# Two layers of graph attention: the second step's transposes at the turn's end, the biases behind h0, one normalization behind h1, other banks in turn 2

### What is the reference?

```python
def attention(h, mask, w_qkv, heads):            # per graph, all in float32
    q, k, v = split(h @ w_qkv)
    scores = einsum('bihd,bjhd->bhij', q, k) * 64 ** -0.5
    scores = where(mask, scores, very_negative)
    return einsum('bhij,bjhd->bihd', softmax(scores), v)

h = maximum(layernorm(x), 0)
h = layernorm(h) * gamma + beta                  # layer 0 alone
x = x + attention(h, adj | eye, w0, 8) @ wo0 + bias0
h = maximum(layernorm(x), 0)
x = x + attention(h, adj, w1, 4) @ wo1 + bias1
```

### What does the change do?

On PE and ACT, the transposes of step S + 1 and their copies move from ahead of the next graph's `qk0` jobs 1, 2, 3 and the job `qk0` 0 to behind them. `turned_behind` and `step_of` adjust the counts that are waited for. On POOL, the two additions of biases wait for h0 of graph n + 2, and the normalization of head 1 of step S + 1 stands behind the wait for h1; on DVE the reciprocal for it stands behind the moments. In turn 2 some jobs take other banks and one normalization of DVE stands later.

```diff
     JOBS = {   # (step, bank, graph relative to the turn)
 ...
         ("v0", 1): (1, 1, 0), ("turn0", 0): (1, 3, 1), ("qk1", 0): (1, 4, -1), ("out1", 0): (1, 0, -3),
         ("qk1", 1): (1, 1, -1), ("qk0", 1): (0, 1, 0), ("qk0", 2): (0, 2, 0), ("qk0", 3): (0, 4, 0),
         ("qk0", 0): (1, 0, 1),
     }
 ...
-                   (2, ("qk1", 0)): 3, (2, ("qk1", 1)): 0}
+                   (2, ("qk1", 0)): 3, (2, ("qk1", 1)): 0, (3, ("qk0", 1)): 0, (3, ("qk0", 2)): 1, (3, ("qk0", 3)): 0}
     def step_of(j, n):
-        return 0 if j == ("turn0", 0) and n < NEW else JOBS[j][0]
+        if j[0] == "turn0" and n < NEW:
+            return 0
+        return -1 if j in (("qk0", 2), ("qk0", 3)) and n > NEW else JOBS[j][0]
+    def turned_behind(n):
+        return (n, ("qk0", 0)) if NEW <= n < G - 1 else (n, ("qk1", 1))
@@ POOL, turns 3 to 31
+                pool.wait_ge(h0_written, clamp(n + 2))
                 add_bias1(n - 2)
                 add_bias0(n - 1)
                 for h in range(HEADS):
                     normalize(S, h)
                 normalize(S + 1, 0)
+                scale1(n - 1)
+                pool.wait_ge(h1_written, n)
                 normalize(S + 1, 1)
-                scale1(n - 1)
-                pool.wait_ge(h1_written, n)
                 normalize(S + 1, 2)
@@ ACT, turns 3 to 31
                 job(n, ("qk1", 1))
-                for h in range(HEADS):
-                    copy_turned(S + 1, h)
                 job(n + 1, ("qk0", 1))
                 job(n + 1, ("qk0", 2))
                 job(n + 1, ("qk0", 3))
                 job(n, ("qk0", 0))
+                for h in range(HEADS):
+                    copy_turned(S + 1, h)
@@ DVE, turn 2
-            norm0_apply(4)
             job(2, ("qk1", 0))
             job(2, ("qk1", 1))
+            norm0_apply(4)
@@ DVE, turns 3 to 31
-                invert(S + 1, 1)
                 job(n, ("out0", 0))
                 norm1_moments(n)
+                invert(S + 1, 1)
@@ PE, turn_probs
                         if OWN + h < BANKS:
-                            pe.wait_ge(job_drained[OWN + h], bank_jobs_at(OWN + h, n, ("qk1", 1)))
+                            pe.wait_ge(job_drained[OWN + h], bank_jobs_at(OWN + h, *turned_behind(n)))
@@ PE, turns 3 to 31
                 job(n, ("out1", 0))
                 job(n, ("qk1", 1))
-                turn_probs(S + 1)
                 job(n + 1, ("qk0", 1))
                 job(n + 1, ("qk0", 2))
                 job(n + 1, ("qk0", 3))
                 job(n, ("qk0", 0))
+                turn_probs(S + 1)
```

More of the change, by code:

```diff
@@ L527, in _ @@
                 normalize(S + 1, 0)
-                normalize(S + 1, 1)
                 scale1(n - 1)
                 pool.wait_ge(h1_written, n)
+                normalize(S + 1, 1)
                 normalize(S + 1, 2)
```

### What did one profiled run look like?

How to read it: one execution, slowest core, us unless ns; L and a number is a source line. 1 busy time by engine, 2 the same in 40 slices (tenths; PEclk the granted TensorE clock), 3 DMA queues, 4 the chain that set the end, 5 groups by cost and what they waited for, 6 DMA issues and landing times.

```text
span 1112.5 us, 28750 instructions
## 1 busy us (share of the span) xinstructions
PE 1088.2 (98%) x9912; PEld 980.0 (88%) x9912; DVE 872.8 (78%) x3046; ACT 823.6 (74%) x2379; POOL 570.8 (51%) x656
## 2 busy tenths in 40 slices
PE   8999999999999999999999999999999999999998
PEld 8898899888898888988889988889888898888987
DVE  7887877888777887778887778877788777888655
ACT  6787678786777777687767778677877768776775
POOL 5764445554464644556444555445564445544353
PEclk9999999999999999999999999999999999999999
DMA  5010110011100011100111001110001110010000
GB/s 178 23 37 15 35 32 25 13 35 34 32 25 23 25 35 35 32 14 25 34 35 32 25 15 33 34 32 28 20 25 35 35 32 22 17 35 25 21 13 30
DMA packets 47774, 34.88 MB, mean 31 GB/s; under 512 B 19472, under 2 KB 46864, under 8 KB 47632
## 3 DMA queue, kind: packets, MB, share of 16 engines
q1 hardware_dynamic: 47344, 33.04, 10.0%
q10 hardware_dynamic: 288, 0.00, 0.0%
HBM read 24.64 MB, written 8.39 MB: 30 GB/s over the span
## 4 chain that ended last, share of the span: by engine, by line
PE 60%; DVE 19%; POOL 8%; ACT 6%; issue 6%; DMA 0%; POOLq 0%; DVEq 0%; ACTq 0%
PE jobs L1288 20%; PE head L1253 12%; PE jobs L1204 9%; PE head L1280 7%; DVE h L856 6%; POOL probs L412 5%; PE head L1288 5%; DVE probs L798 5%; PE head L1204 5%; DVE qk_lo L882 3%; PE head L1369 3%; ACT probs L571 3%; POOL ln_scale L422 2%; ACT qk_hi L612 2%; DVE shift L798 2%
## 5 line engine op out<-in xcount | busy, mean ns | idle before, releaser
L412 POOL TENSOR_TENSOR probs<-probs,inverse 128x512 f32<-128x512 f32 x384 | 406.4, 1088 | 307.4 <-DVE inverse L809 279.5
L571 ACT ACTIVATE probs<-probs,shift 128x256 f32<-128x256 f32 x768 | 380.0, 497 | 70.9 <-DVE shift L798 70.9
L798 DVE CUSTOM_DVE_ANT_0 probs<-head,mask 128x256 f32<-128x256 f32 x768 | 271.8, 419 | 7.5 <-PE head L1253 7.2
L580 ACT ACTIVATE probsT<-head 128x512 f32<-128x512 f32 x384 | 197.1, 605 | 1.9 <-PE head L1280 1.8
L1280 PE MATMUL head<-identity,probs 128*128 128x128 f32 x1536 | 179.2, 273 | 1.5 <-DVE qk_lo L886 1.2
L1280 PEld LDWEIGHTS head<-identity,probs 128*128 128x128 f32 x1536 | 169.3, 141 | 2.2 <-issue 1.6
L571 ACT ACTIVATION_READ_ACCUMULATOR probs<-probs,shift 128x1 f32 x768 | 144.7, 188 | 0.0
L1253 PE MATMUL head<-qk_hi 64*128 64x256 f32 x768 | 120.6, 297 | 12.5 <-DVE qk_lo L882 12.4
L1204 PE MATMUL jobs<-probsT,values 128*64 128x256 f32 x1008 | 114.5, 379 | 0.0
L1253 PE MATMUL head<-qk_lo,qk_hi 64*128 64x256 f32 x768 | 114.4, 279 | 0.0
L1253 PE MATMUL head<-qk_hi,qk_lo 64*128 64x256 f32 x768 | 114.2, 279 | 0.0
(11 more groups left out here) (134 smaller groups left out, 2829.0 us busy)
## 6 DMA issues: line engine op xcount, KB each, us to landing
x_in<-in_x SPq DMA_DIRECT2D x32, 256.0 KB, 2.8
x_again<-in_x SPq DMA_DIRECT2D x32, 256.0 KB, 2.7
out_x<-y SPq DMA_DIRECT2D x31, 256.0 KB, 2.2
adj<-in_adj SPq DMA_DIRECT2D x64, 64.0 KB, 2.5
weights<-in_w SPq DMA_DIRECT2D x8, 128.0 KB, 3.4
weights<-in_w SPq DMA_DIRECT2D x1, 768.0 KB, 7.8
weights<-in_w SPq DMA_DIRECT2D x1, 512.0 KB, 5.1
weights<-in_wo SPq DMA_DIRECT2D x1, 512.0 KB, 6.3
```

The source lines that it names most:

```text
L412: pool.tensor_tensor(head, head, inverse[:, S % 2, h, :].unsqueeze(2).to_broadcast([P, T, N]), ALU.mult).then_inc(probs_written, 1)
L571: last = act.activation(head, head, ACT.Exp, bias=shift[:, S % 2, h, t:t + 1], scale=-1.0, accum_out=sums[:, S % 2, h, t:t + 1])
L580: act.activation(probsT[:, S % 2, h, :, :], head_bank[h][:, :].rearrange("p (t n) -> p t n", t=T), ACT.Copy).then_inc(probsT_written, 1)
L798: last = dve.tensor_tensor_reduce(out=probs[:, k, h, t, :], in0=head_bank[h][:, t * N:(t + 1) * N], in1=mask[:, t, :], scale=-SCALE, scala ...
```

### How long did it take before?

| what | value |
|---|---|
| time, median of 3 runs | 1114.44 us (1114.41 to 1114.59) |
| the profiled execution's own time | 1114.22 us |
| its span in the profile | 1112.5 us |
| PE busy | 1088.2 us (98%) |
| DVE busy | 872.8 us (78%) |
| ACT busy | 823.6 us (74%) |
| POOL busy | 570.8 us (51%) |
| granted TensorE clock | full in every slice |

### Faster or slower?

Change in run time: +2.2%.

The changed kernel takes 1138.70 us (median of 4 runs, 1138.40 to 1138.84), against 1114.43 us before (1114.37 to 1114.59). The ratio is 1.0217, with a 95% interval of 1.0199 to 1.0235: 24.3 us slower. The profiled span grew from 1112.5 to 1137.0 us.

A forecast was written before the change was run, and what follows sets the result against it. PE, busy 98% of the span, was taken to bound the kernel; 1114.4 us plus 46 for the bank 1 stall minus 18 for the closed gap gave about 1143 us, range 1136 to 1150.

The forecast's parts named there:

- The stall: Between `qk1` 1 and `qk0` 1, both on bank 1: PE waits for the drain, 1.5 to 1.7 us per turn, 43 to 48 us.
- PE's gap ahead of each turn's first scores: Last job to first scores: 0.65 us lost per turn; with 24 transposes between, it should close, gaining 18 us in 28 turns.
- the earlier h0: DVE's h0 without POOL's additions in its way: shortens DVE's work but not the bank 1 drain chain; no size given.
- The change at h1: POOL's normalization behind h1: no term in the sum; an earlier h1 appears only in the way to a not slower time.
- Turn 2's other banks: Jobs of turn 2 in other banks: may give a microsecond, once.
- The copies of the transposes: ACT's copies, about 0.5 us per head: stay ahead of the scores that need their banks, so no cost.
- the removal of all of PE's idle time: Earlier h0, h1 and closed gap save 24 us: still 1133 us, or about 1096 without bank 1 stall; not slower: 0.01 faster, 0.01 within 0.2%.

### Why was the prediction right, and where its reasons were not?

The main cause of the measured outcome: the change sets the second layer's job `qk1` 1 and the next graph's `qk0` 1, which fill the same PSUM bank, back to back. PE stands still while ACT and DVE drain that bank. The changed kernel's trace has this wait 28 times with 1.5 us each, 42.1 us in all, where the trace before has none. From one start of a matmul to the next 1.67 us are lost each time, 47 us in 28 turns. With the transposes put back between the two jobs and all else left as changed, the kernel took 1093.7 us in place of 1138.7 us: the move costs 45.0 us. The rest of the change gains 20.7 us, and the difference is the 24.3 us measured.

- **The stall was seen, and sized at 1.5 to 1.7 us in 28 turns (43 to 48 us).** Measured were 1.67 us, 47 us. It could be read from the rows before: the end of ACT's and DVE's drain against the start of the work that had covered it. This carried the forecast of 1143 us (1136 to 1150).

- **PE's gap ahead of each turn's first scores, 0.65 us per turn or 18 us in all, was to close because the transposes would stand between the last job and the scores.** It closed, and was worth less: 0.50 us per turn or 14 us, since the one turn that the forecast read was longer than most (0.77 against 0.70 us) and 0.21 us, not 0.12, pass there without a wait. This was the step whose reason failed. The forecast gave the earlier h0 no part in closing the gap. The transposes need the bank of the same job (`qk0` 2) as the scores, so they can't cover its drain: with the move alone the kernel took 1186.3 us, with a new wait of 31.9 us ahead of the transposes. What sets the drain is DVE's queue, where h0 stands ahead of it and took 2.58 us beside POOL's additions. With nothing but those additions made to wait for h0, h0 took 0.73 us, PE's wait fell from 12.4 to 0.5 us, and the time from 1114.4 to 1104.6 us. In the changed kernel the stall on bank 1 gives DVE a further 1.67 us for this drain; without that stall even the fast h0 was not enough (see below).

- **The change at h1 was priced at nothing.** The forecast counted no gain for the normalization that moved behind h1. POOL's scale for h1 had stood behind a normalization of about 1.04 us, and PE's weight loads waited 11.2 us over the span for h1. With that order alone changed the kernel took 1104.8 us, 9.6 us less. The list of PE's waits shows 0.9 us for it, because the wait stands on the weight loads, which are a list of their own.

- **Small terms.** Turn 2's other banks were to give a microsecond, once. Up to turn 3 the changed kernel gains 1.6 us, of which 0.8 us are there as well with POOL's additions alone made to wait for h0. The rest, about 0.8 us, would be turn 2's; no run has it alone. From the first transpose to the scores PE needs 0.17 us more than from the first transpose to a job (2.71 against 2.54 us), and from the last job to the transposes 0.09 us less than from the last job to the scores (0.12 against 0.21 us, without waits). The forecast counted neither; together they are 2 us in 28 turns. The copies of the transposes stay ahead of the scores, as said: PE's list has no wait for them.

- **The sum.** 47 and 2 us, less 14, 9 and 1.6 us, make 24.4 us; measured were 24.3. The forecast's 28.6 us came near partly by luck: it missed a gain of 9 us at h1, and counted 4 us too much for the closed gap, and the two offset each other in part.

- **A wait can hide another.** With only the banks of the two jobs made different, the changed order took 1121.7 us, 17 us less and not 47: PE then waited 1.23 us per turn ahead of the transposes, for the drain behind h0 in DVE's queue. With h0 behind those drains as well it took 1088.3 us, 26.6 us faster than the kernel before, with the transposes still in their new place. So the order of the change was not the loss, but its order with these banks and this queue of DVE. With the old order and all else as changed (1093.7 us), DVE has the turn's last drain still to do when the scores start. It masks the first score 1.35 us after its start in place of 1.16, and h1 is late for that; the new order covers this drain.

- **The most that could be gained.** As a way to a time that isn't slower the forecast weighed the removal of all of PE's idle time, 24 us, and held that without any stall on bank 1 the kernel would get to about 1096 us. Without that stall alone it took 1121.7 us, and with the second wait gone as well 1088.3 us, more than 24 us below the start: PE's busy time, 1088 us of 1112.5, is modelled and no floor (1079.7 us in that run).

### What carries over to other kernels?

Before moving a stretch of work, write down which drain it covers now, and look whether the two jobs that become neighbours share a buffer; the price is the drain's length in the trace (here 1.7 us per turn), once for each turn. When a gap is to be closed by putting work into it, check that this work doesn't wait for the same signal. Read the waits of the weight loads as well as those of the matmuls, and expect a removed stall to uncover the next one in the queue of the engine that drains: what is idle time for PE can be the time in which DVE catches up.

### What did the runs show of the hardware?

- DVE's `tensor_scalar` from SBUF to SBUF in float32 (128x256) takes 0.42 us on average where POOL is kept away, and 1.21 us on average in the kernel before, where two POOL additions of 1.30 and 1.35 us overlap it. POOL's additions take 1.34 and 1.30 us on average before and 1.29 and 1.32 us after, so the whole cost lands on DVE. In the rows shown POOL's addition had started first (501.26 against 501.43), and each instruction of DVE's pair ended 0.15 us after the addition that it overlapped (502.71 after 502.56, 504.01 after 503.86). The Trainium skill, "SBUF — State Buffer", section "Who interferes with whom", states that `tensor_scalar` can enter a mode that uses a pair of ports shared with GpSimd, and that in this mode whichever of the two issues first holds the pair for its whole instruction while the other blocks. These rows agree with that; that the instruction ran in this mode no run shows directly.
- DVE's low parts, `tensor_tensor` with one input in PSUM, did not suffer from POOL: with only the biases behind h0 one of them takes 0.69 us from 464.00, wholly beside POOL's addition of 463.99 to 465.29, and in the changed kernel one takes the same 0.69 us from 505.17, where POOL stands idle.
- The way from a job's last matmul over ACT and DVE back to PE is 1.79 us from start to start for 128x512 float32, of which 1.29 us are the two copies.
